# Moving own-row half tiles, one-hots and edge columns within the count stage of a graph kernel

## The diff under test

Half tiles are no longer spread evenly: three of them each are put ahead of the counts of groups 4 and 16. The one-hots run three groups ahead instead of two, and some weight steps of experts 1 to 3 stand one group later. In the front the last row tile's high part is made before the first weights' high part, the gate sums of eight tiles come before the last tile's transposes and those of the last two after the first six half tiles, and the edge columns are made before the first weights' low part, with the checks on the edges after it.

```diff
+    MORE, MORE_AT = 3, (4, 16)
+    LEAD = 3
...
         def units_by(g):
-            return AHEAD + (g + 1) * (UNITS - AHEAD) // G
+            more = sum(MORE for k in MORE_AT if g >= k)
+            return AHEAD + more + (g + 1) * (UNITS - AHEAD - MORE * len(MORE_AT)) // G
...  (ScalarE)
-                if t + 1 < NT:
+                if t + 1 < NT - 1:
                     high_parts(t + 1)
                 ...
                 halves_T(t)
+                if t == NT - 3:
+                    high_parts(NT - 1)
...
-                source_rows(0)
-                source_rows(1)
+                for g in range(LEAD):
+                    source_rows(g)
                 for g in range(G):
-                    if g + 2 < G:
-                        source_rows(g + 2)
-                    if g in (4, 15, 31):
-                        wr_high(1 + (4, 15, 31).index(g))
+                    if g + LEAD < G:
+                        source_rows(g + LEAD)
+                    if g in (4, 16, 31):
+                        wr_high(1 + (4, 16, 31).index(g))
...  (VectorE)
+            def edge_checks():      # the second half of edge_columns, now a function of its own
...
+            edge_columns()
             wr_low(0)
-            edge_columns()
+            edge_checks()
             scale_b0(0)
...
-                hots(0)
-                hots(1)
+                for g in range(LEAD):
+                    hots(g)
                 r_out(0)
                 for g in range(G):
-                    if g in (1, 12, 26):
+                    if g in (1, 13, 26):
                         w0_max(...)
-                    if g in (3, 14, 28):
+                    if g in (3, 15, 28):
                         w0_scales(...)
-                    if g in (6, 17, 33):
+                    if g in (6, 18, 33):
                         wr_low(...); scale_b0(...)
-                    if g + 2 < G:
-                        hots(g + 2)
+                    if g + LEAD < G:
+                        hots(g + LEAD)
                     add_counts(g)
...  (TensorE)
                 mm.then_inc(S["hT_ps"], 1)
-            pe.wait_ge(S["gw_lo"], 1)
-            for t in range(NT):
-                gates(t)
+                if t == NT - 2:
+                    pe.wait_ge(S["gw_lo"], 1)
+                    for k in range(NT - 2):
+                        gates(k)
...  (in r_half, at a tile's first half)
+                    if r in (1, 2):
+                        pe.wait_ge(S["hT_ready"], NT - 2 + r)
...
             for j in range(AHEAD):
                 r_half(j)
+            gates(NT - 2)
+            gates(NT - 1)
```

More of the change, by code:

```diff
@@ L1074, in _ @@
             with dve.If(need_slow == 0):
-                hots(0)
-                hots(1)
+                for g in range(LEAD):
+                    hots(g)
                 r_out(0)
                 for g in range(G):
-                    if g in (1, 12, 26):
-                        w0_max(1 + (1, 12, 26).index(g))
-                    if g in (3, 14, 28):
-                        w0_scales(1 + (3, 14, 28).index(g))
-                    if g in (6, 17, 33):
-                        wr_low(1 + (6, 17, 33).index(g))
-                        scale_b0(1 + (6, 17, 33).index(g))
-                    if g + 2 < G:
-                        hots(g + 2)
+                    if g in (1, 13, 26):
+                        w0_max(1 + (1, 13, 26).index(g))
+                    if g in (3, 15, 28):
+                        w0_scales(1 + (3, 15, 28).index(g))
+                    if g in (6, 18, 33):
+                        wr_low(1 + (6, 18, 33).index(g))
+                        scale_b0(1 + (6, 18, 33).index(g))
+                    if g + LEAD < G:
+                        hots(g + LEAD)
                     add_counts(g)
```

## The computation

```python
h = relu(layernorm(x))
gates = softmax(h @ gate_W + gate_b);  top_v, top_i = top_k(gates, 2)
inv_deg = where(deg > 0, 1 / max(deg, 1), 0)

def sage_conv(h, W_l, b_l, W_r):
    aggr = segment_sum(h[src], dst, num_segments=n) * inv_deg
    return aggr @ W_l + b_l + h @ W_r

for e in range(4):
    h_e = relu(sage_conv(relu(sage_conv(h, Wl[e,0], bl[e,0], Wr[e,0])), Wl[e,1], bl[e,1], Wr[e,1]))
out = x + sum over the two chosen e of top_v * h_e
```

## Baseline

| | before |
|---|---|
| median of 3 executions | 668.5 us (666.93 to 673.53) |
| profiled execution's own time | 666.92 us |
| its span | 665.2 us |
| PE busy | 589.2 us, 89% |
| DVE busy | 410.3 us, 62% |
| ACT busy | 292.6 us, 44% |
| PE share of the chain that ended last | 64% |
| DVE share of that chain | 15% |

### Profiler output for the unedited kernel

One profiled execution on the slowest core, in us unless ns is written; L12 is line 12 of the kernel. 1 busy time (PEld: TensorE's weight loads), 2 busy tenths in 40 slices (PEclk: granted clock), 3 DMA queues, 4 the chain that ended last, 5 costly groups with the idle time before them and its releaser, 6 DMA issues.

```text
span 665.2 us, 10898 instructions
## 1 busy us (share of the span) xinstructions
PE 589.2 (89%) x3486; PEld 308.0 (46%) x3486; DVE 410.3 (62%) x983; ACT 292.6 (44%) x573; POOL 139.3 (21%) x152
## 2 busy tenths in 40 slices
PE   2377979799998999997989989989999999999991
PEld 2243545445443466543434445444545555545440
DVE  7877999999996959478887545242533333333230
ACT  5657989998882135352442221224222222222220
POOL 2010000000000005820200113144343433333311
PEclk9999989899999989999999999999999999999996
DMA  8846515142112982565766442453434343433310
GB/s 266 262 138 218 211 51 191 60 174 81 60 53 76 343 255 87 185 179 203 245 230 208 144 124 63 102 162 115 123 101 122 106 146 116 135 113 112 130 43 10
DMA packets 44900, 95.49 MB, mean 144 GB/s; under 512 B 11838, under 2 KB 11966, under 8 KB 44768
## 3 DMA queue, kind: packets, MB, share of 16 engines
q1 hardware_dynamic: 31392, 49.71, 22.5%
q0 software_dynamic: 13440, 44.87, 21.2%
HBM read 63.49 MB, written 32.45 MB: 144 GB/s over the span
## 4 chain that ended last, share of the span: by engine, by line
PE 64%; DVE 15%; DMA 7%; issue 6%; ACT 5%; DVEq 1%; POOL 0%; SPq 0%; POOLq 0%; ACTq 0%
PE ring L1634 13%; PE ps_a L1596 8%; PE ps_z L1391 7%; PE ps_a L1588 7%; PE ring L1375 6%; PE ring L1560 5%; PE ring L1493 4%; PE ps_a L1391 4%; PE ps_a L1560 2%; DVE W L998 2%; DMA out_dram<-tb,tab 2%; DVE hotA L1053 2%; DMA W32b<-in_L_gnn_Wr_dram 2%; ACT W L638 2%; DMA W<-in_L_gnn_Wr_dram 1%
## 5 line engine op out<-in xcount | busy, mean ns | idle before, releaser
L659 ACT ACTIVATE zt<-iota,nslo_c 125x128 f16<-125x128 f16 x288 | 90.3, 386 | 12.2 <-PE ring L1375 6.5
L1634 PE MATMUL ring<-h,csel 128*128 (+1 forms) x396 | 89.1, 379 | 0.0
L1391 PE MATMUL ps_z<-Wr,hT 128*128 128x512 f16 (+1 forms) x312 | 78.2, 392 | 0.2 <-DVE Rout L957 0.2
L1053 DVE TENSOR_SCALAR hotA<-iota,col_c 125x160 f16<-125x160 f16 (+3 forms) x320 | 73.9, 301 | 0.5 <-issue 0.5
L1311 DVE SCALAR_TENSOR_TENSOR ahl<-ring,tab,ahl 128x512 f16<-128x512 f32 x23 | 17.3, 751 | 87.9 <-ACT ahl L757 87.9
L1596 PE MATMUL ps_a<-W,agT 128*128 x276 | 63.4, 379 | 7.1 <-DVE agT L1318 4.6
L1375 PE MATMUL ring<-hotA,hotB 125*128 125x160 f16 (+3 forms) x320 | 54.7, 302 | 13.3 <-DVE hotA L1053 7.5
L1588 PE MATMUL ps_a<-W,hsel 128*128 x276 | 63.4, 379 | 0.9 <-DVE hsel L1288 0.9
L1634 PEld LDWEIGHTS ring<-h,csel 128*128 128x128 f16 (+1 forms) x396 | 38.7, 98 | 45.5
L1560 PE MATMUL ring<-W0ab,aT 128*128 128x512 f16 (+1 forms) x264 | 58.1, 379 | 0.0
L743 ACT ACTIVATE tb<-tb,tab 128x512 f32<-128x512 f32 x23 | 16.6, 721 | 92.7 <-DVE tb L1296 92.7
(11 more groups left out here) (272 smaller groups left out, 871.1 us busy)
## 6 DMA issues: line engine op xcount, KB each, us to landing
W<-in_L_gnn_Wl_dram POOLq DMA_DIRECT2D x10, 1024.0 KB
R_dram<-Rout SPq DMA_DIRECT2D x36, 256.0 KB
H_dram<-h SPq DMA_DIRECT2D x36, 256.0 KB
W<-in_L_gnn_Wr_dram POOLq DMA_DIRECT2D x6, 1024.0 KB
b1r<-in_L_gnn_bl_dram SPq DMA_DIRECT2D x23, 256.0 KB, 3.7
h<-R_dram SPq DMA_DIRECT2D x4, 1024.0 KB
h<-R_dram SPq DMA_DIRECT2D x3, 1280.0 KB, 11.5
C<-C SPq DMA_DIRECT2D x1, 2925.0 KB, 12.6
```

The source lines that it names most:

```text
L659: nc.scalar.activation(absB[:, g % 2, c, :], iota16[0:EP, 0:P], ACT.Abs, bias=nslo_c[:, c, g:g + 1]).then_inc(S["absB_ready"], 1)
L1053: ins = V.tensor_scalar(hotA[:, u, c, 0:width], iota16[0:EP, 0:width], cols[:, c, gi], None, ALU.is_equal)
L1391: mm = T.matmul(ps_r[r % 3][0:ROWS[t], :], hT[:, b, f, t * P:t * P + ROWS[t]], Wr16[:, e % 2, a, f, :], start=(f == 0 and n == 0), stop=(f ...
L1634: mm = T.matmul(ring[0][:], columns_of(i)[0:ROWS[s], s, :], hrow(s, b), start=False, stop=(s == NT - 1 and b == 1))
```

## Expected

The prediction took VectorE to bound the count stage up to roughly 160 us and TensorE after it. Half tiles 2.9, lead and later maximum 1.4 and front 1.5 sum to 5.8 us, giving 662.7 us, range 657.0 to 668.5.

## Timing with the edit

The edit saved 0.78% of the run time.

The changed kernel takes 664.99 us (median of 13 runs, 663.26 to 667.39) against 670.23 us for the kernel before in the same runs (666.83 to 673.53). The ratio is 0.9922, with a 95% interval of 0.9899 to 0.9946: faster by 0.8%, about 5.2 us.

A forecast was written before the change was run, and what follows sets the result against it.

The forecast's parts named there:

- The term for this part: Count stage, 80 to 100 us: one-hots three groups ahead and a later second maximum cover VectorE's weight wait, up to 1.4 us.
- Where the bound changes hands: Count stage, about 53 to 211 us: VectorE sets the pace up to roughly 160 us, TensorE after it.
- TensorE's six waits for one-hots: Count stage: TensorE waits 7.5 and 5.7 us for VectorE's one-hots, six times in all, around the three long weight maxima.
- the prediction's largest term (2.9 us): Behind 160 us, some 24 groups carry 68/64 instead of 74/64 of a 1.29 us half tile each: 2.9 us gained.
- its other side: First two maxima: moved half tiles wait for PSUM, delaying count and VectorE by up to 2 x 3.9 us; about 673 us.
- The front (1.5 us): Before the last low part: earlier high part and edge columns use VectorE's 2.64 us of idle, counted as 1.5 us gained.
- The later stages only moved: Stages behind the count stage: they should only move, with no gain or loss counted.

## Looking back

### Why the prediction was right, and where its terms were not

The prediction was 662.7 us, 5.8 us below the 668.5 us it started from. Measured were 5.2 us by the medians (670.23 to 664.99 us, ratio 0.9922) and 5.9 us by the end of the last count (211.6 to 205.7 us). The sum was right and the division was not: one term was too small and two were too large, so the close hit is in part luck.

**The main cause** is that VectorE and ScalarE make one-hots three groups ahead instead of two (the longer lead) and that the weight steps of the second weight pair stand one group later. This pair of edits alone on the kernel before took 664.43 us against 669.40 us, ratio 0.9936 (0.9906 to 0.9967), and ended the last count 3.9 us earlier. The whole change, at 0.9922 (0.9899 to 0.9946), cannot be told from it. Added to the new front the same pair lowered the median by 2.2 us (666.73 to 664.58), and added to the moved half tiles, which were placed one and two groups earlier without it, by 4.3 us (668.45 to 664.14).

**The term for this part was mis-sized.** The prediction gave it "up to the 1.4 us of idle", for covering VectorE's wait for the weights. That half of it was sound in kind: with the longer lead alone VectorE waited 1.41 us for the second weights, and moving the maximum one group later removed this wait and ended the last count 2.0 us earlier (209.7 to 207.7 us). What the prediction left out is the lead itself, 1.9 us (211.6 to 209.7 us). While VectorE is inside a long operation, TensorE can go on with every group whose one-hots are made; with one group more it has one count, and the half tile that goes with it, more behind it when the wait ends. It pays at the last such operation, the low part of the last of these weights, 2.34 us on VectorE. In the kernel before TensorE waited until 142.44 us for the one-hots of group 35, and from there to the end of the last count it needed 69.1 us. With the longer lead alone it waited until 142.65 us for those of group 36 and then needed 67.1 us; with the later steps as well until 140.65 us, and again 67.1 us.

**Where the bound changes hands** was put too late. The prediction had VectorE set the pace up to roughly 160 us, and TensorE's six waits for one-hots all around the maxima. Three of them, 10.6 of 13.2 us, do stand at the maxima; the other three stand behind the long low parts, and the last of these, 1.53 us until 142.44 us, is the last wait at all. In the changed kernel TensorE is busy without a break from 124.59 us, when it takes up work behind the third maximum, to the last count's end at 205.66 us. Behind that point a half tile done early is worth its full 1.30 us: from the count of group 36 to the end of the last count TensorE needed 67.1 us with evenly spread half tiles and 63.2 us with moved ones, so 3.9 us rather than the predicted 2.9 us.

**The half tiles, the prediction's largest term (2.9 us), hardly showed in the time.** Alone they gave a ratio of 0.9984 (0.9950 to 1.0017), and the changed kernel without them took 664.58 us against 664.99 us with them. What they win behind the third maximum they partly give back ahead of it, by the mechanism that the prediction named as its other side: they stand ahead of a count and need a PSUM tile that VectorE empties only after the maximum. The count of group 16 came at 97.1 us with them and at 90.6 us without, after a wait of 3.62 us for the tile, and the third maximum began 1.6 us later. It was a smaller loss than the feared 2 x 3.9 us: VectorE itself waited for that count only 1.52 us, and at the first place not at all. In both pairs of traces 2.0 to 2.1 us were left as a gain at the last count. Part of this is where the stage began in each profile: from the start of the first maximum on, the moved half tiles are worth 1.1 us beside the rest of the change and 0.6 us beside the longer lead with the old front, but 3.5 us on the kernel before, where one-hots run only two groups ahead. The clock may have hidden another part of the gain. The mean granted clock was 0.974 in the 13 executions of the changed kernel and 0.978 in the 10 without the moved half tiles. Between executions of one and the same kernel, 0.001 of clock went with about 0.3 us (all kernels taken together; 0.04 to 0.74 us in single ones), so 0.004 is, as an estimate, 1.2 us. Whether the moved half tiles lower the clock or the executions happened to differ was not tested.

**The front (1.5 us) was mis-sized too, as far as the traces show.** VectorE did begin the one-hots 1.6 us earlier, as argued. What the prediction left out is VectorE's next wait: with the one-hots made it waits for the first count, 4.29 us before and 4.38 us after. That count stands behind TensorE's six half tiles, which began 1.2 us earlier, and now also behind 0.7 us of gate sums, so it began 0.5 us earlier (53.76 to 53.25 us), and so did the first maximum. The medians do not settle it: the front alone gave 0.9968 (0.9942 to 0.9995), some 2 us, but at a mean granted clock of 0.979 against 0.976, and the changed kernel with the old front took 664.14 us, no more than with the new one. The gains of the parts (0.9936, 0.9968 and 0.9984 alone) would multiply to 0.989, and the whole gave 0.9922; the intervals are wider than this difference, so whether the parts overlap is not shown.

**The later stages only moved**, as predicted. The profile shows them 4.5 us longer in the changed kernel (458.1 against 453.6 us), but PE was busy 6.0 us longer there, 424.1 against 418.0 us, for the same 2509 matmuls: the granted clock was 0.97 against 0.98. The same part took between 452.8 and 458.1 us in the ten profiles, and the medians, 5.2 us apart, do not carry a loss of 4.5 us. These are the windows behind the last count, before and after (us, busy time and number of instructions of PE, of its weight loads, of DVE, ACT and POOL, then the granted clock, the DMA share and GB/s):

```profile
211.60:665.20 453.60, 418.03 (x2509) 215.91 (x2509) 222.18 (x377) 125.71 (x174) 127.05 (x125) 0.98 0.45 144
...
205.70:663.80 458.10, 424.07 (x2509) 217.54 (x2509) 222.21 (x377) 125.68 (x174) 127.06 (x125) 0.97 0.45 142
```

What the clock costs shows in the matmuls themselves. In the changed kernel six matmuls of 512 columns take 1.30 us in the chain at the full clock, 216 ns each, and 2.56 us, 427 ns each, from 125.65 to 128.21 us, behind TensorE's wait of 3.26 us at the third maximum, where the granted clock of 124.5 to 129.3 us was 0.50; these are the levels of 2.4 and 1.2 GHz:

```profile
124.59 1.27 PE L1385 MATMUL ring<-hotA,hotB 125*128 125x260 f16 x5 [3.26 <-DVE hotB L1065]
125.65 2.77 PE L1404 MATMUL ps_a<-Wr,hT 128*128 128x512 f16 x6
128.21 1.29 PE L1385 MATMUL ring<-hotA,hotB 125*128 125x260 f16 x5
```

The Trainium skill, page "TensorE: Matmul & The Clock Gate", section "Wait — 56ns, not 53.3ns?", gives 215.7 and 426.7 ns from start to start for that size; this case's traces agree.

### What to carry to other kernels

When one engine has long operations that others wait behind, find the last wait behind which another engine is the bound to the end of the stage (here behind an operation of 2.34 us, not behind the last one of 4.4 us), and count the other engine's work that is left there; work done before that point is worth its full time, less what the wait ends later for it. A longer lead let the bound engine use the wait at little cost (0.2 us); filler work put ahead of the thing others wait for must have its buffers free, or the wait moves to the filler. Test the parts alone and left out before the sum is explained, and measure in a trace from the last event that the part cannot have moved.

### What the runs showed of the hardware

The same 36 matmuls ahead of the first count took 9.4 us in one profile (43.20 us to the end of the row at 52.62) and 10.8 us in another, that of the kernel with the half tiles alone moved (43.24 to 54.02 us), with the same start and directly behind the gate sums in both. The difference lies in the first ones: 12 matmuls took 4.24 us in the one and 5.28 us in the other.

```profile
43.24 5.28 PE L1393 MATMUL ps_a<-Wr,hT 128*128 128x512 f16 x12
48.31 5.71 PE L1393 MATMUL ps_z<-Wr,hT 128*128 128x512 f16 x24
```

At first two of these matmuls begin 0.42 us apart (5.07 us for the first twelve here) and later 0.22 us, and the turn to full speed comes at different moments. The granted clock of the profile does not show it: it reads 1.00 for 43.2 to 48.3 us here. Likewise the six matmuls behind the first count after the third maximum took 2.77 us in the changed kernel's profile, against 1.46 us for six later ones. So a single pair of profiles can place an event of this stage only within 1 to 2 us, as much as the parts of this change are worth. Counted from the first maximum, behind the start, three pairs of kernels that differ only in the front agreed within 0.1, 0.4 and 0.9 us.
